# One hand-loaded activation table for logarithm and exponential, low-rank products moved into a norm, output biases added by VectorE

## The chip, the cores and the metric

One core of one Trainium2 chip runs the whole program. The metric is device time in microseconds (us); the kernel before has a median of 2971.61 us in 3 runs (2967.3 to 2972.8).

## What is computed

The reference is a chain of six residual blocks on x (4 x 256 x 256, float32) with a context of 4 x 4096 x 192, each behind a layer norm: a cross attention with the 32 largest scores of each row, whose result modulates a convolution (s4d) and a gelu feed-forward (called mlp here); a rotary self attention; a feed-forward with quantised weights and low-rank additions; a full cross attention to the context; a latent attention with three branches; a mixture of 16 experts.

```
x = x + L0_xattn(layernorm(x), ctx, ...)      # ends in: h = gelu(h @ W1 + b1) @ W2 + b2; layernorm(xt + h)
x = x + L0_attn(layernorm(x), ...)
x = x + L0_ffn(layernorm(x), ...)             # W is fake_quant(W); + 2 * (x @ A.T) @ B.T; + b
x = x + L1_xattn(layernorm(x), ctx, ...)
x = x + L1_attn(layernorm(x), ...)
x = x + L1_ffn(layernorm(x), ...)
```

The low-rank terms are folded into the weights ahead of use: with `delta = 2 * A.T @ B.T`, the weight of the feed-forward is the quantised weight plus delta.

## The kernel before, in words

The 1024 tokens lie as 8 tiles of 128 partitions x 256 values (`m.x`). The program is a row of stages, one per block or part of one. A stage writes out a list of instructions for each engine by hand, in the order in which that engine will run them, with semaphores between the lists; all engines meet at a stage's end. So the order of work is the order of the code, engine by engine.

The stages that the change touches, in order of time:

- `convolution_stage` (780 to 815 us of the span). SP issues the loads of the convolution's matrix, of both feed-forwards' weights (`ffn_loads`, `mlp_loads`). VectorE multiplies the spectra (`conv_z`, L1247 to L1253). PE turns the factors A (L1193), ScalarE copies them (`conv_aT`, L1227), PE makes eight low-rank products into two banks `conv_dp` (L1204, L1208), each of which ScalarE scales into `film_delta` (L1231); behind them in PE's list stand the convolution's own products (`conv_bp`, L1217), which VectorE modulates (L1259, L1262).
- `norm_stage` with the name norm_ffn (815 to 832). VectorE takes statistics of all 8 tiles, ScalarE the square root (L241), VectorE normalises tile by tile (L205), PE turns the tile (L234), ScalarE copies it to `xnT` (L259).
- `film_mlp_stage` (832 to 938). `first_products` and `gelus` fill `mlp_hT`; in `second_products` PE makes for each tile a one-row matmul with the bias (L1652) and eight products (L1654), and behind tile t the turn of the normalised tile t - 2 (L1721). VectorE adds the tile to `y`, and two norms follow tile by tile (`out` and `b`): VectorE's statistics (`measure_tile`, L1686, L1688), ScalarE's `root_tile`, VectorE's `normalise_tile` (L1712), the turn, ScalarE's `copy_tile` (L1727). Ahead of the tiles VectorE quantises the weights of the other feed-forward and adds `delta`, after GpSimd's maximum over partitions.
- `rotary_attention_stage` (938 to 1108), 16 groups of heads; five of eight output tiles are finished inside the loop, and `root_tile` with them; the rest follows at the end.
- `ffn_stage` (1108 to 1179), the same helpers as the mlp, one norm.
- `context_attention_stage` (1179 to 2260), 16 windows, and then for each of the 8 tiles eight output products (L2169), one norm, a turn, a copy.

A norm by tiles takes its root as the exponential of minus half the logarithm:

```
def root_tile(nc, act, n, t, eps):
    act.wait_ge(n.var_ready, t + 1)
    nc.scalar.activation(n.logs[:, t:t + 1], n.agg[:, t, 1:2], ACT.Ln, bias=eps).then_inc(n.log_done, 1)
    act.wait_ge(n.log_done, t + 1)
    nc.scalar.activation(n.rstd[:, t:t + 1], n.logs[:, t:t + 1], ACT.Exp, scale=-0.5).then_inc(n.rstd_ready, 1)
```

In the kernel before the tables of ScalarE are loaded by instructions that the build puts in itself, ahead of a function that the table then present does not hold; they have no line of their own and carry that of the function (L1693 for the logarithm, L1695 for the exponential).

Of the kernel before, what the change touches and what calls it, by code (L numbers as in the profile page):

```python
# [141 lines left out]

def norm_stage(nc, name, m, src, out_tok=None, gain_cols=None, bias_cols=None, rms=False, turn=True, loads=None,
               gain_landed=None, kept=None):
# [3 lines left out]
    with Stage(nc, name) as st:  # L148
# [12 lines left out]
        with nc.Block() as block:  # L161
# [996 lines left out]
def convolution_stage(nc, m, a, kf, zf, fo, y, k_mlp, f, delta):  # L1158
# [5 lines left out]
    with Stage(nc, "conv") as st:  # L1164
# [4 lines left out]
        ap_, dp = st.ps("ap", [RANK, 2, BANK]), st.ps("dp", [P, 2, BANK])  # L1169
        aT = st.sb("aT", [RANK, DC + HC, P])  # L1170
        a_ready, a_done, d_ready, d_done = st.sem("a_ready"), st.sem("a_done"), st.sem("d_ready"), st.sem("d_done")
# [6 lines left out]
        with nc.Block() as block:  # L1178
# [7 lines left out]
            def _(pe):  # L1186
# [9 lines left out]
                for n in range(8):  # L1196
                    if n == 0:
                        pe.wait_ge(a_done, 1)
                    if n == 4:
                        pe.wait_ge(a_done, 3)  # L1200
                    if n >= 2:
                        pe.wait_ge(d_done, n - 1)
                    if n < 4:
                        ins = nc.tensor.matmul(dp[:, n % 2, :], aT[:, n // 2, :], f.b1l[:, n % 2 * BANK:(n % 2 + 1) * BANK],  # L1204
                                               start=True, stop=True)
                    else:
                        for c in range(2):
                            ins = nc.tensor.matmul(dp[:, n % 2, c * D:(c + 1) * D], aT[:, DC + 2 * (n - 4) + c, :],  # L1208
                                                   f.b2l[:], start=True, stop=True)
                    ins.then_inc(d_ready, 1)  # L1210
# [12 lines left out]
            def _(act):  # L1223
                for r in range(3):
                    n = min(4, DC + HC - 4 * r)
                    act.wait_ge(a_ready, r + 1)
                    nc.scalar.copy(aT[:, 4 * r:4 * r + n, :], ap_[:, r % 2, 0:n * P].rearrange("r (c p) -> r c p", c=n)  # L1227
                                   ).then_inc(a_done, 1)
                for n in range(8):
                    act.wait_ge(d_ready, n + 1)  # L1230
                    nc.scalar.mul(delta[:, n // 4, n % 4 * BANK:(n % 4 + 1) * BANK], dp[:, n % 2, :],  # L1231
                                  LORA).then_inc(d_done, 1)
                act.wait_ge(d_done, 8)
# [32 lines left out]
class MlpKeep:  # L1266

    def __init__(self, st):
        self.w1, self.w2 = st.sb("mlp_w1", [P, DC, HID]), st.sb("mlp_w2", [P, HC, D])  # L1270
        self.b1, self.b2 = st.sb("mlp_b1", [P, HC]), st.sb("mlp_b2", [1, D])
# [8 lines left out]
def mlp_loads(a, k, sp):  # L1280
# [6 lines left out]
    sp.dma_start(k.b2[:], a["L0_xattn_b2"].rearrange("(o d) -> o d", o=1)).then_inc(k.landed, 16)  # L1287
# [42 lines left out]
def rotary_attention_stage(nc, m, k):  # L1330
# [7 lines left out]
    with Stage(nc, "self") as st:  # L1338
# [26 lines left out]
        with nc.Block() as block:  # L1365
# [220 lines left out]
            def _(act):  # L1586
# [60 lines left out]
def second_products(nc, pe, m, k, hT, yp, y_ready, y_done, r):  # L1647
    for t in range(NT):
# [1899 lines left out]
```

## Time and profile before

| what | us |
|---|---|
| median of 3 runs | 2971.61 |
| lowest, highest run | 2967.3, 2972.8 |
| the profiled execution, its own time | 2968.29 |
| span of the profiled execution | 2966.1 |
| busy: PE, VectorE, ScalarE, GpSimd | 2483.4, 1566.1, 1164.0, 862.0 |

The profile is one execution. PE is TensorE's matmuls, PEld its weight loads, DVE VectorE, ACT ScalarE, POOL GpSimd, SP the engine that issues the loads. Busy time is a sum over the span and says nothing of what waits for what; the timeline of an engine shows, behind each group of instructions, how long the engine sat idle before it and what ended that (`[1.96 <-ACT ctx_e_rstd L1695]`).
### The profile page before, as it was taken

The numbers are of one execution on the slowest core, as the hardware profiler recorded it, in microseconds if no ns is written. First come the engines' busy times: TensorE is split into PE (matmuls) and PEld (weight loads), VectorE is DVE, ScalarE is ACT, GpSimd is POOL, SyncE is SP. The second block draws the span as 40 slices with busy tenths as digits, with TensorE's granted clock in tenths as the row PEclk, the third lists the DMA queues.
The fourth block names the chain that finished last, engine by engine and source line by source line (L and its number), as shares of the span: only waits on it lengthen the run. The fifth ranks groups of instructions, "written<-read, shape, count | busy, mean of one in ns | idle before, by whom it ended". The sixth has DMA issues, their size and how long they took to land. (4 is left out here: it accounts for less than half of the span.)

```text
span 2966.1 us, 59257 instructions
## 1 busy us (share of the span) xinstructions
PE 2483.4 (84%) x24588; PEld 1684.5 (57%) x24588; DVE 1566.1 (53%) x3390; ACT 1164.0 (39%) x1455; POOL 862.0 (29%) x485
## 2 busy tenths in 40 slices
PE   6686867476877878799999999999995889988398
PEld 3254544243445655467776766776754477777276
DVE  3989898977443541344444444444514444543532
ACT  3565656524254245244333443334433133332111
POOL 0334343301000000166565565656670100000000
PEclk8587777677787989999999999999996899999599
DMA  3012111010210000200100100100002000000452
GB/s 116 1 33 56 53 56 51 1 48 1 70 41 1 2 2 20 60 1 2 44 2 2 44 1 2 27 18 1 1 1 88 0 3 3 3 3 3 172 213 100
DMA packets 63300, 99.69 MB, mean 34 GB/s; under 512 B 8055, under 2 KB 48778, under 8 KB 58684
## 3 DMA queue, kind: packets, MB, share of 16 engines
q1 hardware_dynamic: 62844, 95.76, 10.4%
q8 instruction: 199, 3.26, 0.5%
q14 instruction: 65, 0.53, 0.1%
q0 software_dynamic: 192, 0.13, 0.0%
HBM read 94.76 MB, written 1.05 MB: 32 GB/s over the span
## 5 line engine op out<-in xcount | busy, mean ns | idle before, releaser
L2029 POOL TENSOR_TENSOR ctx_total<-ctx_total,ctx_pT 128x1024 f32<-128x1024 f32 x240 | 565.0, 2354 | 349.8 <-ACT ctx_pT L2236 348.0
L2236 ACT ACTIVATE ctx_pT<-ctx_work 128x1024 f32<-128x1024 f32 x256 | 262.2, 1024 | 543.0 <-PE ctx_work L2076 537.1
L2196 DVE TENSOR_REDUCE ctx_tops<-ctx_sc 128x1 f32<-128x512 f32 x512 | 329.3, 685 | 272.6 <-PE ctx_sc L2117 268.1
L2048 PE MATMUL ctx_acc<-ctx_pT,ctx_v 128*64 128x256 f32 x2048 | 277.5, 392 | 1.2 <-DVE ctx_o_all L2184 1.1
L2076 PE MATMUL ctx_work<-ctx_qT,ctx_kT 64*128 64x256 f32 x2048 | 264.4, 378 | 0.0
L516 DVE MAX8 keep_xn<-topk_s 128x8 f32<-128x128 f32 x1024 | 226.4, 278 | 29.0 <-ACT topk_s L700 28.3
L2076 PEld LDWEIGHTS ctx_work<-ctx_qT,ctx_kT 64*128 64x128 f32 x2048 | 197.0, 189 | 34.1
L2104 PEld LDWEIGHTS ctx_proj<-ctx_wv,ctx_ctxR 64*128 64x128 f32 x3072 | 191.1, 189 | 19.6 <-DVE ctx_v L2208 13.0
L2104 PE MATMUL ctx_proj<-ctx_wv,ctx_ctxR 64*128 64x128 f32 x3072 | 195.5, 274 | 7.0 <-DVE ctx_v L2208 4.8
L2090 PE MATMUL ctx_proj<-ctx_ctxR,ctx_wk 64*128 64x256 f32 x1536 | 192.2, 384 | 3.8 <-ACT ctx_kTb L2242 2.9
L429 PE MATMUL topk_work<-topk_kT,topk_qT 32*128 32x512 f32 x512 | 195.3, 856 | 0.0
L386 POOL TENSOR_TENSOR topk_s<-topk_s 128x1024 f32<-128x1024 f32 x60 | 141.8, 2378 | 167.7 <-DVE topk_s L604 165.5
L2048 PEld LDWEIGHTS ctx_acc<-ctx_pT,ctx_v 128*64 128x64 f32 x2048 | 124.2, 136 | 114.2 <-issue 61.1
L2208 DVE COPY ctx_v<-ctx_proj 128x1024 f32<-128x1024 f32 x64 | 78.2, 1222 | 207.5 <-PE ctx_proj L2104 207.5
L604 DVE SCALAR_TENSOR_TENSOR topk_s<-topk_s,keep_xn,topk_e 128x1024 f32<-128x1024 f32 x128 | 155.0, 1279 | 35.1 <-ACT topk_e L729 19.6
L2090 PEld LDWEIGHTS ctx_proj<-ctx_ctxR,ctx_wk 64*128 64x128 f32 x1536 | 147.9, 190 | 28.4 <-ACT ctx_kTb L2242 7.2
L426 PE MATMUL topk_work<-topk_hide,topk_pick 32*128 32x512 bf16 x256 | 66.6, 514 | 110.4 <-ACT topk_s L700 104.4
L700 ACT COPY topk_s<-topk_work 128x1024 f32<-128x1024 f32 x128 | 125.1, 1010 | 83.0 <-PE topk_work L429 44.2
L729 ACT ACTIVATE topk_e<-topk_s,topk_shift 128x2048 f32<-128x2048 f32 x64 | 126.4, 1999 | 15.1 <-DVE topk_s L604 14.0
L426 PEld LDWEIGHTS topk_work<-topk_hide,topk_pick 32*128 32x128 bf16 x256 | 14.0, 104 | 193.6 <-ACT topk_s L700 180.6
L384 POOL TENSOR_TENSOR topk_s<-topk_s 128x1024 f32<-128x1024 f32 x28 | 65.9, 2354 | 175.8 <-DVE topk_s L604 175.8
L453 PE MATMUL topk_acc<-topk_ctx,keep_xn 128*128 128x192 f32 x512 | 106.9, 360 | 11.4 <-ACT keep_xn L737 11.4
(557 smaller groups left out, 4251.8 us busy)
## 6 DMA issues: line engine op xcount, KB each, us to landing
moe_w<-in_moe_w_dram SPq DMA_DIRECT2D x32, 1024.0 KB, 7.5
topk_ctxc<-in_ctxT_dram SPq DMA_DIRECT2D x64, 192.0 KB, 3.0
topk_ctx<-in_ctx_dram SPq DMA_DIRECT2D x4, 3072.0 KB, 13.8
ctx_ctxR<-in_ctxT_dram SPq DMA_DIRECT2D x64, 192.0 KB, 3.7
film_mlp_w<-in_L_xattn_W_dram SPq DMA_DIRECT2D x2, 1024.0 KB
branches_vw<-in_lat_ws_dram SPq DMA_DIRECT2D x1, 1536.0 KB, 6.7
branches_v<-in_lat_ww_dram SPq DMA_DIRECT2D x1, 1536.0 KB, 14.1
keep_x<-in_x_dram SPq DMA_DIRECT2D x1, 1024.0 KB, 5.3
```

What stands on the lines that cost most here:

```text
L386: nc.gpsimd.tensor_tensor(sa, sa, slot(u, 1)[:, quarter(c)], ALU.add).then_inc(added, 1)
L429: ins = nc.tensor.matmul(work[:, r % 2, x, :], qT[h, q * P:(q + 1) * P], kT[h, n * BANK:(n + 1) * BANK], start=False, stop=True)
L516: ins = v.max(cand[:, x, 8 * c:8 * c + 8], slot(u, x)[:, c * W:(c + 1) * W])
L604: v.scalar_tensor_tensor(out=sx, in0=sx, scalar=top[:, u % 2, x, K_TOP - 1:K_TOP], in1=e_quarter(u, x, c), op0=ALU.is_ge, op1=ALU.mult).th ...
L729: nc.scalar.activation(e_half(u, x, half), slot(u, x)[:, half * HALF:(half + 1) * HALF], ACT.Exp, bias=shift[:]).then_inc(e_ready, 1)
L2029: ins = nc.gpsimd.tensor_tensor(sums, sums, p, ALU.add)
L2048: ins = nc.tensor.matmul(acc[H2[e], 0:T], v[:, slot, g, e * CD:(e + 1) * CD], pT[:, s % PS, e, j, :], start=(g == 0), stop=(g == KT_N - 1))
L2076: ins = nc.tensor.matmul(work[:, e, j * T:(j + 1) * T], kT[H2[e], slot, g * P:(g + 1) * P], qT[H2[e], slot, :], start=False, stop=(j == 1))
L2090: ins = nc.tensor.matmul(proj[:, x, cols], wk[H2[x], k, pair * P:(pair + 1) * P], ctxR[H2[x], c, k, cols], start=(k == 0), stop=(k == CK - 1))
L2104: ins = nc.tensor.matmul(proj[:, x, cols], ctxR[H2[x], s // 2, k, cols], wv[H2[x], k, pair * P:(pair + 1) * P], start=(k == 0), stop=(k == ...
L2196: nc.vector.tensor_reduce(tops[:, k, w // TPB:w // TPB + 1], sc[:, (2 * w + e) % 3, :], X, ALU.max).then_inc(max_free, 1)
L2236: nc.scalar.activation(pT[:, s % PS].rearrange("p e j t -> p e (j t)"), work[:], ACT.Exp).then_inc(p_ready, 1)
```

## The change

Three things. First, ScalarE loads one table set that holds both logarithm and exponential by hand, once in each of the four stages with a norm by tiles: behind the gelus of the mlp and of the feed-forward, behind the value copies of the rotary attention, and behind the windows of the context attention. The automatic loads ahead of each L1693 and L1695 are no longer there: ScalarE's list has 23 loads instead of 99. Second, two of the eight low-rank products stay in the convolution's stage, and six (`n` from 2 to 7) go into the norm behind it, ahead of the turns on PE, four of their copies ahead of the square root and two behind it; the buffers live as long as both stages. PE waits for all three copies of the turned factors before the first product. Third, the output biases of the mlp and the feed-forward are loaded to all 128 partitions and added by VectorE to the 8 tiles at once, and the one-row matmul of each tile goes.

On PE, from the turned factors (conv_ap) over the low-rank products (conv_dp, then lowrank_dp) and the convolution's products (conv_bp) to the first turn of the norm, the list before was:

```order
L1193 MATMUL conv_ap<-keep_ident,attn_ffn_hold 16x128 x10
L1204 MATMUL conv_dp<-attn_ffn_hold,conv_aT 128x512 x4
L1208 MATMUL conv_dp<-attn_ffn_hold,conv_aT 128x256 x8
L1217 MATMUL conv_bp<-conv_z,conv_fb 128x512 x16
L1178 UNCONDITIONAL_BRANCH
L223 UNCONDITIONAL_BRANCH
L228 UNCONDITIONAL_BRANCH
L228 ISA
L234 MATMUL norm_ffn_turned<-keep_ident,norm_ffn_normed 128x128 x2
```

and with the change it is:

```order
L1228 MATMUL conv_ap<-keep_ident,attn_ffn_hold 16x128 x10
L156 MATMUL lowrank_dp<-attn_ffn_hold,film_aT 128x512 x2
L1240 MATMUL conv_bp<-conv_z,conv_fb 128x512 x16
L1213 UNCONDITIONAL_BRANCH
L250 UNCONDITIONAL_BRANCH
L156 MATMUL lowrank_dp<-attn_ffn_hold,film_aT 128x512 x2
L160 MATMUL lowrank_dp<-attn_ffn_hold,film_aT 128x256 x8
L258 UNCONDITIONAL_BRANCH
L258 ISA
L264 MATMUL norm_ffn_turned<-keep_ident,norm_ffn_normed 128x128 x2
```

Six products moved from ahead of the convolution's products to the head of the norm's list.

On ScalarE, over the same stretch (film_delta is a copy of a product, norm_ffn_std the square root, keep_xnT the copy of a turned tile), before:

```order
L1227 COPY conv_aT<-conv_ap 16x512 x2
L1227 COPY conv_aT<-conv_ap 16x256
L1231 ACTIVATE film_delta<-conv_dp 128x512 x8
L1178 UNCONDITIONAL_BRANCH
L238 UNCONDITIONAL_BRANCH
L241 ACT_TABLE_LOAD
L241 ACTIVATE norm_ffn_std<-norm_ffn_var,norm_ffn_eps 128x8
```

and now:

```order
L1250 COPY film_aT<-conv_ap 16x512 x2
L1250 COPY film_aT<-conv_ap 16x256
L167 ACTIVATE film_delta<-lowrank_dp 128x512 x2
L1213 UNCONDITIONAL_BRANCH
L268 UNCONDITIONAL_BRANCH
L167 ACTIVATE film_delta<-lowrank_dp 128x512 x4
L274 ACT_TABLE_LOAD
L274 ACTIVATE norm_ffn_std<-norm_ffn_var,norm_ffn_eps 128x8
L167 ACTIVATE film_delta<-lowrank_dp 128x512 x2
```

The load of the square root's table stood first in the norm and now stands behind four copies.

On ScalarE at the start of the rotary attention (self_v is the copy of the values, self_shift the shift that PE's first scores read), before:

```order
L1727 COPY keep_xnT<-mlp_turned 128x2x128 x2
L1750 UNCONDITIONAL_BRANCH
L1585 UNCONDITIONAL_BRANCH
L1605 COPY self_v<-self_acc 128x2x4x16 x16
L1596 CAST self_shift<-self_S 128x256
L1591 ACTIVATE self_pT<-self_S 128x1536
```

and now:

```order
L1747 COPY keep_xnT<-mlp_turned 128x2x128 x2
L1770 UNCONDITIONAL_BRANCH
L1605 UNCONDITIONAL_BRANCH
L1625 COPY self_v<-self_acc 128x2x4x16 x16
L1631 ACT_TABLE_LOAD
L1616 CAST self_shift<-self_S 128x256
L1611 ACTIVATE self_pT<-self_S 128x1536
```

The hand load stands between the last value copy and the first shift.

The diff, cut to its core:

```diff
+def delta_product(nc, pe, f, r, n):
+    if n >= 2:
+        pe.wait_ge(r.d_done, n - 1)
+    if n < 4:
+        ins = nc.tensor.matmul(r.dp[:, n % 2, :], r.aT[:, n // 2, :], f.b1l[:, n % 2 * BANK:(n % 2 + 1) * BANK],
+                               start=True, stop=True)
+    else:
+        for c in range(2):
+            ins = nc.tensor.matmul(r.dp[:, n % 2, c * D:(c + 1) * D], r.aT[:, DC + 2 * (n - 4) + c, :], f.b2l[:],
+                                   start=True, stop=True)
+    ins.then_inc(r.d_ready, 1)
...
+def delta_copy(nc, act, r, n):
+    act.wait_ge(r.d_ready, n + 1)
+    nc.scalar.mul(r.delta[:, n // 4, n % 4 * BANK:(n % 4 + 1) * BANK], r.dp[:, n % 2, :], LORA).then_inc(r.d_done, 1)
...
@@ norm_stage, PE
                     return
+                if low_rank is not None:
+                    for n in range(2, 8):
+                        delta_product(nc, pe, *low_rank, n)
                 pe.sem_inc(turned_ready, 2)
@@ norm_stage, ScalarE
+                if low_rank is not None:
+                    for n in range(2, 6):
+                        delta_copy(nc, act, low_rank[1], n)
                 act.wait_ge(var_ready, 1)
                 nc.scalar.activation(std[:], var[:], ACT.Sqrt, bias=epst[:, 0:1]).then_inc(std_ready, 1)
+                if low_rank is not None:
+                    for n in range(6, 8):
+                        delta_copy(nc, act, low_rank[1], n)
@@ convolution_stage, PE (the loop over n in range(8) goes)
+                pe.wait_ge(a_done, 3)
+                for n in range(2):
+                    delta_product(nc, pe, f, r, n)
                 pe.wait_ge(landed, 16)
@@ mlp_loads, and the same for f.b2 in ffn_loads
-    sp.dma_start(k.b2[:], a["L0_xattn_b2"].rearrange("(o d) -> o d", o=1)).then_inc(k.landed, 16)
+    sp.dma_start(k.b2[:], a["L0_xattn_b2"].partition_broadcast(P)).then_inc(k.landed, 16)
@@ rotary_attention_stage, ScalarE
                     values_copied(n)
+                nc.scalar.preload_act_table_set("natural_log_exp_and_others")
                 act.wait_ge(eps_set, 1)
                 shifted(0)
@@ second_products
-        nc.tensor.matmul(out, m.ones[0:1, :], k.b2[:], start=True, stop=False)
         for f in range(HC):
-            ins = nc.tensor.matmul(out, hT[:, f, t * P:(t + 1) * P], k.w2[:, f, :], start=False, stop=(f == HC - 1))
+            ins = nc.tensor.matmul(out, hT[:, f, t * P:(t + 1) * P], k.w2[:, f, :], start=(f == 0), stop=(f == HC - 1))
@@ film_mlp_stage, ScalarE (ffn_stage the same)
                 gelus(nc, act, k, hT, hp, h_ready, h_done)
+                nc.scalar.preload_act_table_set("natural_log_exp_and_others")
@@ film_mlp_stage, VectorE
                 link(v.tensor_tensor(m.x[:], m.x[:], k.off[:].unsqueeze(1).broadcast_to([P, NT, D]), ALU.add))
+                link(v.tensor_tensor(y[:], y[:], k.b2[:].unsqueeze(1).broadcast_to([P, NT, D]), ALU.add))
                 dve.wait_ge(top_ready, 1)
@@ ffn_stage, VectorE
                 link(v.memset(eps[:], EPS))
+                link(v.tensor_tensor(m.x[:], m.x[:], f.b2[:].unsqueeze(1).broadcast_to([P, NT, D]), ALU.add))
@@ context_attention_stage, ScalarE
                 over_windows(act, window)
+                nc.scalar.preload_act_table_set("natural_log_exp_and_others")
```

## Rows read from the trace of the kernel before

**Rows 1.** Grouped lines of ScalarE: line, operation, tiles, count | busy us, mean ns

```profile
L1695 ACT ACT_TABLE_LOAD x40 | 51.3, 1283 | 0.7
...
L2236 ACT ACTIVATE ctx_pT<-ctx_work 128x1024 f32<-128x1024 f32 x256 | 262.2, 1024 | 543.0 <-PE ctx_work L2076 537.1 <-POOL ctx_total L2029 5.9
...
L2242 ACT COPY ctx_kT<-ctx_proj 128x1024 f32<-128x1024 f32 x64 | 64.8, 1012 | 37.3 <-PE ctx_proj L2090 37.3
```

**Rows 2.** Timeline, end of the context attention: start us, us, engine [idle before]

```profile
2227.22 7.93 PE L2169 MATMUL ctx_work<-ctx_wo,ctx_o_all 128*128 128x256 f32 x24 [2.41 <-DVE ctx_o_all L2184]
...
2242.11 0.44 PE L1721 MATMUL ctx_sc<-keep_ident,keep_xn 128*128 128x128 f32 x2 [0.95 <-DVE keep_xn L1712]
...
2242.38 1.89 PE L2169 MATMUL ctx_work<-ctx_wo,ctx_o_all 128*128 128x256 f32 x8
...
2243.49 1.28 ACT L1695 ACT_TABLE_LOAD   x1
...
2245.02 0.41 DVE L1712 TENSOR_SCALAR keep_xn<-keep_x,ctx_e_agg,ctx_e_rstd 128x256 f32<-128x256 f32 x1 [1.96 <-ACT ctx_e_rstd L1695]
...
2259.74 0.37 ACT L1727 COPY keep_xnT<-ctx_sc 128x256 f32<-128x256 f32 x1 [0.69 <-PE ctx_sc L1721]
```

**Rows 3.** Timeline of the second feed-forward, a tile's bias and products, and its end

```profile
1152.23 0.69 PE L1652 MATMUL ffn_yp<-attn_ffn_hold,keep_ones 1*128 1x256 f32 x2
...
1152.86 3.72 PE L1654 MATMUL ffn_yp<-attn_ffn_hold,ffn_hT 128*128 128x256 f32 x16
...
1174.38 0.38 PE L1721 MATMUL ffn_turned<-keep_ident,keep_xn 128*128 128x128 f32 x2
...
1178.76 0.37 ACT L1727 COPY keep_xnT<-ffn_turned 128x256 f32<-128x256 f32 x1 [0.69 <-PE ffn_turned L1721]
```

**Rows 4.** Timeline of the mlp stage: one tile on PE, the last tiles

```profile
908.44 0.69 PE L1721 MATMUL mlp_turned<-keep_ident,keep_xn 128*128 128x128 f32 x2 [3.06 <-DVE keep_xn L1712]
...
909.06 1.21 PE L1652 MATMUL mlp_yp<-film_mlp_b,keep_ones 1*128 1x256 f32 x2
...
931.20 0.18 DVE L1688 BATCH_NORM_AGGREGATE mlp_b_agg<-mlp_b_stats 128x2 f32<-128x6 f32 x1
...
936.20 0.41 DVE L1712 TENSOR_SCALAR keep_xn<-keep_x,mlp_b_agg,mlp_b_rstd 128x256 f32<-128x256 f32 x1 [2.97 <-ACT mlp_b_rstd L1695]
```

**Rows 5.** Timeline of the convolution stage, ScalarE, PE and VectorE

```profile
782.77 0.84 ACT L1227 COPY conv_aT<-conv_ap 16x512 f32<-16x512 f32 x2 [0.28 <-PE conv_ap L1193]
...
783.09 7.19 PE L1204 MATMUL conv_dp<-attn_ffn_hold,conv_aT 16*128 16x512 f32 x8
...
785.20 0.60 ACT L1231 ACTIVATE film_delta<-conv_dp 128x512 f32<-128x512 f32 x1 [1.58 <-PE conv_dp L1204]
...
791.67 0.69 DVE L1253 TENSOR_TENSOR conv_z<-conv_part 128x512 f32<-128x512 f32 x1
...
797.04 16.51 PE L1217 MATMUL conv_bp<-conv_z,conv_fb 128*128 128x512 f32 x32
```

**Rows 6.** Timeline of the norm behind the convolution, ScalarE

```profile
815.50 1.28 ACT L241 ACT_TABLE_LOAD   x1 [17.76 <-PEq L1178]
...
823.36 0.30 ACT L241 ACTIVATE norm_ffn_std<-norm_ffn_var,norm_ffn_eps 128x8 f32<-128x8 f32 x1 [6.58 <-DVEq L184]
```

**Rows 7.** Windows: stretch, us, busy us of engines, PEclk, DMA share, GB/s

```profile
783.00:797.00 14.00, 14.00 (x25) 7.59 (x24) 8.96 (x13) 4.79 (x9) 0.00 (x0) 0.50 0.68 226
...
880.00:927.00 47.00, 34.44 (x97) 24.35 (x96) 11.46 (x33) 31.25 (x44) 0.00 (x0) 0.71 0.00 0
```

**Rows 8.** Timeline of the mlp stage, VectorE's wait for the maximum

```profile
843.60 0.17 DVE L1792 TENSOR_SCALAR mlp_scale<-mlp_top 128x2 f32<-128x2 f32 x1 [3.98 <-POOL mlp_top L1758]
```

**Rows 9.** Timeline of the rotary attention's start, PE

```profile
954.60 0.29 PE L1454 MATMUL self_S<-self_shift,self_pick 32*128 32x256 bf16 x4 [1.01 <-ACT self_shift L1596]
```

**Rows 10.** Timeline of the rotary attention's end, VectorE and ScalarE

```profile
1094.54 0.41 DVE L1712 TENSOR_SCALAR keep_xn<-keep_x,self_c_agg,self_c_rstd 128x256 f32<-128x256 f32 x1 [5.30 <-ACT self_c_rstd L1695]
...
1107.86 0.37 ACT L1727 COPY keep_xnT<-self_S 128x256 f32<-128x256 f32 x1 [0.97 <-PE self_S L1721]
```

More of the change, by code:

```diff
@@ L140, in _, with __init__ @@
                 sp.wait_ge(stored, 16)
+class LowRank:
+    def __init__(self, st, short):
+        self.aT, self.delta = st.sb("aT", [RANK, DC + HC, P]), st.sb("delta", [P, 2, DC * HID])
+        self.dp = short.ps("dp", [P, 2, BANK])
+        self.d_ready, self.d_done = st.sem("d_ready"), st.sem("d_done")
+def delta_product(nc, pe, f, r, n):
[12 more added lines that the diff above has]
+    nc.scalar.mul(r.delta[:, n // 4, n % 4 * BANK:(n % 4 + 1) * BANK], r.dp[:, n % 2, :], LORA).then_inc(r.d_done, 1)
 def norm_stage(nc, name, m, src, out_tok=None, gain_cols=None, bias_cols=None, rms=False, turn=True, loads=None,
-               gain_landed=None, kept=None):
+               gain_landed=None, kept=None, low_rank=None):
     with Stage(nc, name) as st:
@@ L1168, in convolution_stage @@
         bp = st.ps("bp", [P, 4, BANK])
[L1169 to L1171 removed]
+        ap_ = st.ps("ap", [RANK, 2, BANK])
+        a_ready, a_done = st.sem("a_ready"), st.sem("a_done")
         landed, step = st.sem("landed"), st.sem("step")
@@ L1195, in _ @@
                         ins.then_inc(a_ready, 1)
[L1196 to L1210, printed above, removed]
+                pe.wait_ge(a_done, 3)
+                for n in range(2):
+                    delta_product(nc, pe, f, r, n)
                 pe.wait_ge(landed, 16)
@@ L1223, in _ @@
             def _(act):
[L1224 to L1227, printed above, removed]
+                for q in range(3):
+                    n = min(4, DC + HC - 4 * q)
+                    act.wait_ge(a_ready, q + 1)
+                    nc.scalar.copy(r.aT[:, 4 * q:4 * q + n, :], ap_[:, q % 2, 0:n * P].rearrange("r (c p) -> r c p", c=n)
                                    ).then_inc(a_done, 1)
[L1229 to L1233, printed above, removed]
+                for n in range(2):
+                    delta_copy(nc, act, r, n)
             @block.vector
@@ L1826, in __init__ @@
         self.b1l, self.b2l = part(HID, rows=RANK), part(D, rows=RANK)
-        self.b1, self.b2 = part(HC), part(D, rows=1)
+        self.b1, self.b2 = part(HC), part(D)
         self.landed, self.lora_landed = st.sem("landed"), st.sem("lora_landed")
@@ L2257, in _ @@
                 over_windows(act, window)
+                nc.scalar.preload_act_table_set("natural_log_exp_and_others")
                 act.wait_ge(eps_set, 1)
@@ L3424, in front_part @@
                 y, k = sf.sb("y", [P, NT, D]), MlpKeep(sf)
-                delta = sf.sb("delta", [P, 2, DC * HID])
-                convolution_stage(nc, m, a, kf, zf, fo, y, k, f, delta)
-                norm_stage(nc, "norm_ffn", m, y, gain_cols=k.cols[:, 0, :], bias_cols=k.cols[:, 1, :],
-                           gain_landed=(k.landed, MLP_LOADS))
-                film_mlp_stage(nc, m, a, k, f, s, y, delta)
+                with Stage(nc, "lowrank") as short:
+                    r = LowRank(sf, short)
+                    convolution_stage(nc, m, a, kf, zf, fo, y, k, f, r)
+                    norm_stage(nc, "norm_ffn", m, y, gain_cols=k.cols[:, 0, :], bias_cols=k.cols[:, 1, :],
+                               gain_landed=(k.landed, MLP_LOADS), low_rank=(f, r))
+                film_mlp_stage(nc, m, a, k, f, s, y, r)
             rotary_attention_stage(nc, m, s)
```

10 lines of the change are left out of this document (5 added, 5 removed).

## Prediction

> **What bounds the kernel now.** I read the grouped lines of ScalarE first, to see where table loads stand at all; then the timeline of the stages that the change touches, engine by engine, to see which wait ends last in each; then the granted clock of those stretches. Most of the span, the two large context attentions and the experts, is left as it is. The lines show 40 loads ahead of an exponential, 1283 ns each [rows 1], and as many of the same length ahead of a logarithm, 103 us of ScalarE's time. That is no forecast, since what a load costs depends on who waits behind it.
>
> The reader is to see four different situations. In the last tiles of the context attention the token norm is bound by ScalarE: the load for the exponential ends, the exponential runs, VectorE has sat idle 1.96 us for it, and PE turns the tile only after that [rows 2]. In the second feed-forward PE runs without a gap and the loads lie beside it until the last tile [rows 3]. In the first feed-forward (mlp) the loop goes from VectorE to PE and back: PE waits 3.06 us for VectorE's normalised tile, VectorE then waits for PE, and ScalarE is on time except in the last two tiles [rows 4]. In the convolution PE first works through eight low-rank products, one after the other, before the convolution's own products [rows 5].
>
> The sum is made against the profiled execution, 2968.29 us; the median of the three runs, 2971.61, stands 3.3 us above it.
>
> **The change part by part.**
>
> *Low-rank products.* The eight products run from 783.09 to 797.04, 1.74 us each; the convolution's products follow at 797.04 for 16.51 us, although VectorE had its last input ready at 791.67 + 0.69 = 792.4 and the first half earlier [rows 5]. Six products leave this place: 6 x 1.74 = 10.5 us. The new wait asks for all three copies of the turned factors before product 0 and not for the first alone; the last two end at 782.77 + 0.84 = 783.61 [rows 5], 0.5 us after that product starts now: gain 10.0. The second half's input (792.4) comes before PE needs it (first half about 787 to 796), so it does not take back the gain. In the norm, ScalarE idles from the end of its load to the square root at 823.36 [rows 6], and PE until after it. There the six products stand ahead of the turns, and ScalarE makes four copies, then loads the square-root table, then takes the root, which VectorE's chain waits for. At the pace of the rows (1.74 us a product, since the clock stayed at 0.50, the 1.2 GHz level, through all these 16-row products [rows 7]), copies 2 to 5 end about 2.7 + 3 x 1.74 = 7.9 us after the stage's start at about 815.5, where the load of [rows 6] now starts, so at 823.4 in the old time scale; the load, which was hidden at 815.50, now ends at 824.7, and the root is 1.3 us late. Products 6 and 7 end at about 825.9, as the first normalised tile arrives. Cost +1.3 (bounds: 0 if PE keeps the 2.4 GHz level that it had at the end of the convolution, +10 if nothing overlaps). Sum of this part: -8.7.
>
> *Biases.* Eight one-row matmuls (two passes each) leave PE's list in either feed-forward. In the second one a bias takes 0.63 us from its start to that of the products [rows 3], and PE is the bound: 8 x 0.63 = -5.0. In the mlp, five of the eight take 0.63, and three, at the lower clock, 1.15: the one at 909.06 is 1.21 long [rows 4], and the products start 0.06 before its end, as they do in [rows 3]. Sum -6.6. VectorE gets one 128x2048 addition more in each; it falls into a wait of 3.98 us for GpSimd's maximum in the mlp [rows 8], and in the other into VectorE's wait for PE's first tile, while PE works through all of the stage's first products. If the cover were gone, each would cost less than that first wait is long. The broadcast loads of 128 KB end with the other loads of the convolution, long before anyone waits for them.
>
> *Tables, context attention.* PE's first three tiles end at 2227.22 + 7.93 = 2235.15. A tile at PE's own pace is a turn (2242.11 to 2242.38) and eight products (1.89): 2.16 us [rows 2]; now two loads and two functions stand in the chain of every tile. Five tiles more: 2246.0. What follows the last product is read from the other feed-forward: from 1174.38 to the end of the last copy, 1178.76 + 0.37, is 4.75 us, of which one load, 1.28, goes [rows 3]: 3.5. End 2249.5 against 2259.74 + 0.37 = 2260.1: -10.6. The hand load there falls into an idle stretch of ScalarE: 0.
>
> *Tables, second feed-forward.* PE-bound, so only that one load: -1.3.
>
> *Tables, mlp.* Nothing in the loop. At the end, the last tile's statistics are ready at 931.20 + 0.18; logarithm and exponential take 0.3 + 0.2, so the last normalisation starts at about 932.0, not 936.20 [rows 4]: -4.2.
>
> *Tables, rotary attention.* Its hand load stands between the value copies and the first shift, for which PE already waits 1.01 us [rows 9]: +1.3 (bounds 0, if a load of the set already there costs nothing, and 1.28). The four roots inside the loop I count at nothing: the timeline has PE wait there for VectorE's division, and without that cover they would give a load or less. At the end, VectorE's fifth normalisation waits 5.30 us for ScalarE and holds up the last division by about a microsecond; three more tiles follow, each with two loads on ScalarE [rows 10]. Without loads VectorE sets the pace. With the division a microsecond earlier (it now starts right behind that normalisation), three additions with their statistics of about 1.1 us and two normalisations of about 0.4 follow, then half a microsecond for the last root and 1.6 for normalisation, turn and copy: in all some 8.2 from 1093.9 to 1102.5 with the gaps between. The stage ends now at 1107.86 + 0.37 [rows 10]: -5.7.
>
> On the price of a load the trace shows 1.28 us and nothing beside it: in [rows 2] the load at 2243.49 ends at 2244.77, and VectorE's normalisation, which needs the exponential behind that load, starts at 2245.02, 0.25 us on. The Trainium skill, "ScalarE: Activation LUTs", What ACT_TABLE_LOAD costs, adds about 1.38 us of drain to the 1283 ns at every switch to another set. By that the hand load in the rotary attention would cost up to 2.66 and the sum would be an estimated 1.4 us smaller. The rows show no such drain, so I go by 1.28.
>
> Sum: -8.7 - 5.0 - 6.6 - 10.6 - 1.3 - 4.2 + 1.3 - 5.7 = -40.8, so 2927.5 for an execution like the profiled one, and 2930.8 beside the median. I say **2930 us**.
>
> **The rivals.**
>
> *The clock of the mlp loop.* From 880 to 927 the granted clock was 0.71, between its levels [rows 7]: five tiles in 47 us. At 2.4 GHz throughout, a tile would be 3.06 + 0.3 + 3.6 = 7.0 us (products as in [rows 3]), 35 us: 12 less instead of the 4.7 counted for these five biases, 2923. At 1.2 GHz throughout it would be 3.06 + 0.7 + 7.1 = 10.9, 54 us: 7 more, 2942. Less work between the same gaps speaks for the lower clock, a busy stretch that is still as long as the gap or longer speaks against it.
>
> *Low-rank work given back.* If the six products do not fit beside the norm's statistics, because VectorE's first normalisation waits for PE's signal behind them, the 8.7 us are lost: 2939. For it: the root now stands behind four copies and a load. Against: almost 8 us of idle PE and ScalarE ahead of the root [rows 6].
>
> *The loads are not dropped.* If automatic loads still stood ahead of each function, the tables' 20.5 us would not come: 2951. The order of ScalarE's list speaks against it, with 23 loads instead of 99.
>
> *Slower.* From the rotary attention to the context attention, exponentials now read the shared table. If a function from it took longer, the 256 of the context attention [rows 1] would pay, in a chain in which PE waits for each, and 16 of the rotary attention. At 272 of them the whole gain is gone at 40.8 / 272 = 0.15 us each; at 0.2 us more each, a fifth of 1024 ns, it costs 54 us: 2984. Against it: a plain copy of the same 128x1024 shape takes 1012 ns, an exponential 1024 [rows 1], so the time follows the elements and not the function.
>
> **How the numbers follow.** The sum as worked out 0.65, with its own range 2924 to 2937; full clock in the mlp loop 0.08, low clock 0.08; low-rank work given back 0.10; loads not dropped 0.04; slower exponentials 0.03; the rest, 0.02, for no visible change. The range 2920 to 2942 takes in the first four. Two thousandths, 6 us, is about what a measurement of this kernel can tell from no change; all cases but the last two are further below than that: faster 0.95, same 0.02, slower 0.03.
>
> **What would show it.** Right: 23 loads on ScalarE; the convolution's products starting near 787 and ending near 803; the context attention's last eight tiles some 2.2 us apart, with VectorE waiting for PE and not for ScalarE; no one-row matmul in either feed-forward; the root in the norm behind a visible load. Wrong: tiles of the context attention still above 3 us apart, exponentials of 128x1024 above 1.03 us, the six products ending after the first normalised tile by more than 2 us, or a mlp loop that takes 47 us or more for its last five tiles.

## The result, and the profile after

| what | before | after |
|---|---|---|
| median, us | 2969.45 (4 runs, 2962.39 to 2972.8) | 2915.18 (4 runs, 2913.98 to 2921.2) |
| profiled execution, its span | 2968.29, 2966.1 | 2913.98, 2912.0 |
| busy: PE, VectorE, ScalarE, GpSimd | 2483.4, 1566.1, 1164.0, 862.0 | 2446.0, 1570.4, 1068.1, 860.8 |

The ratio is 0.9824, 95% interval 0.9801 to 0.9848. The forecast was 2930, 2920 to 2942: the change is faster, as said, clear of the scatter though by less than 2%. It gained 54 us and not 41, so the time lies below the range.

Both spans are cut at the same places, the first instruction of each stage (a memset of VectorE in most), and the durations compared. The forecast is the prediction's sum by stage:

| stretch | before | after | difference | forecast |
|---|---|---|---|---|
| ahead of the convolution (not touched) | 780.9 | 778.3 | -2.6 | 0 |
| convolution | 34.67 | 24.68 | -10.0 | -10.0 |
| norm | 17.28 | 17.28 | 0.0 | +1.3 |
| mlp | 105.41 | 84.31 | **-21.1** | -10.8 |
| rotary attention | 170.47 | 171.33 | **+0.9** | -4.4 |
| second feed-forward | 70.89 | 62.68 | -8.2 | -6.3 |
| context attention | 1084.89 | 1073.56 | -11.3 | -10.6 |
| the rest (not touched) | 701.59 | 699.86 | -1.7 | 0 |

Two stages are off, in opposite directions: the mlp by 10.3 us, the rotary attention by 5.3.

In the convolution, two low-rank products are left and the convolution's own start behind them; the other six stand at the head of the norm (timeline of PE, to be read against [rows 5]):

```profile
781.13 3.77 PE L156 MATMUL lowrank_dp<-attn_ffn_hold,film_aT 16*128 16x512 f32 x4 [0.50 <-ACT film_aT L1250]
784.84 16.12 PE L1240 MATMUL conv_bp<-conv_z,conv_fb 128*128 128x512 f32 x32
802.94 1.95 PE L156 MATMUL lowrank_dp<-attn_ffn_hold,film_aT 16*128 16x512 f32 x4 [1.99 <-PEq L1213]
804.73 5.77 PE L160 MATMUL lowrank_dp<-attn_ffn_hold,film_aT 16*128 16x256 f32 x16
```

On ScalarE in the norm [rows 6], the load now follows four copies and no longer stands at the stage's start, yet the root behind it still waits 1.75 us for VectorE, so the load costs nothing:

```profile
807.74 1.28 ACT L274 ACT_TABLE_LOAD   x1
...
810.77 0.30 ACT L274 ACTIVATE norm_ffn_std<-norm_ffn_var,norm_ffn_eps 128x8 f32<-128x8 f32 x1 [1.75 <-DVEq L211]
```

In the mlp [rows 4] the one-row matmul is gone, PE's wait of 3.06 us is as it was, but only the first looped tile is slow (5.31 us of products); from the next turn on a tile has 3.62, and the turns follow each other 6.95 us apart (timeline of PE, and VectorE's last normalisation, which waits 0.30 where it waited 2.97):

```profile
863.91 0.44 PE L1741 MATMUL mlp_turned<-keep_ident,keep_xn 128*128 128x128 f32 x2 [3.06 <-DVE keep_xn L1732]
864.18 5.31 PE L1674 MATMUL mlp_yp<-film_mlp_w,mlp_hT 128*128 128x256 f32 x16
872.54 0.44 PE L1741 MATMUL mlp_turned<-keep_ident,keep_xn 128*128 128x128 f32 x2 [3.06 <-DVE keep_xn L1732]
872.82 3.62 PE L1674 MATMUL mlp_yp<-film_mlp_w,mlp_hT 128*128 128x256 f32 x16
879.50 0.44 PE L1741 MATMUL mlp_turned<-keep_ident,keep_xn 128*128 128x128 f32 x2 [3.06 <-DVE keep_xn L1732]
...
902.50 0.41 DVE L1732 TENSOR_SCALAR keep_xn<-keep_x,mlp_b_agg,mlp_b_rstd 128x256 f32<-128x256 f32 x1 [0.30 <-ACT mlp_b_rstd L1715]
```

The windows say why (stretch, us, busy PE, PEld, VectorE, ScalarE, GpSimd, clock). The stretch in [rows 7], 47 us at 0.71, is not cut at the tiles; from the first to the sixth turn in the loop, five whole tiles, the kernel before took 50.78 us at 0.73:

```profile
878.96:929.74 50.78, 35.48 (x101) 24.90 (x101) 14.01 (x41) 34.10 (x50) 0.00 (x0) 0.73 0.00 0
```

Now the clock is 1.00 for four of the five tiles:

```profile
872.54:900.36 27.82, 15.57 (x72) 12.53 (x73) 11.23 (x33) 5.46 (x20) 0.00 (x0) 1.00 0.00 0
922.42:931.00 8.58, 6.93 (x103) 5.57 (x104) 1.92 (x2) 1.45 (x1) 0.00 (x0) 0.50 0.01 3
```

The second of these rows is the start of the rotary attention, and it stands at 0.50. There the hand load holds up the first shift, and PE waits 2.42 us for it where it waited 1.01 [rows 9] (timeline, ScalarE and PE):

```profile
920.61 1.28 ACT L1631 ACT_TABLE_LOAD   x1
921.91 0.37 ACT L1616 CAST self_shift<-self_S 128x256 bf16<-128x256 f32 x1
...
922.42 0.40 PE L1474 MATMUL self_S<-self_shift,self_pick 32*128 32x256 bf16 x4 [2.42 <-ACT self_shift L1616]
922.59 1.09 PE L1476 MATMUL self_S<-self_qk 32*128 32x256 f32 x8
```

At the end of that stage VectorE waits 2.58 us for the fifth root and no longer 5.30 [rows 10], and the last copy follows 10.3 us behind it, where it was 13.3. To have the stage's end apart from its start, it is measured from the four normalisations ahead of that wait. They start at 1087.88 in the trace before, 20.85 us ahead of the next stage:

```profile
1087.88 1.37 DVE L1712 TENSOR_SCALAR keep_xn<-keep_x,self_c_agg,self_c_rstd 128x256 f32<-128x256 f32 x4
```

With the change they start at 1060.75, 15.15 us ahead of it (timeline, VectorE and ScalarE):

```profile
1060.75 1.37 DVE L1732 TENSOR_SCALAR keep_xn<-keep_x,self_c_agg,self_c_rstd 128x256 f32<-128x256 f32 x4
1064.70 0.41 DVE L1732 TENSOR_SCALAR keep_xn<-keep_x,self_c_agg,self_c_rstd 128x256 f32<-128x256 f32 x1 [2.58 <-ACT self_c_rstd L1715]
...
1075.03 0.37 ACT L1747 COPY keep_xnT<-self_S 128x256 f32<-128x256 f32 x1 [0.34 <-PE self_S L1741]
```

In the second feed-forward a tile, turn to turn, takes 3.67 us; [rows 3] has one of 4.49 (1152.23 + 4.49 is the next bias). In the context attention it is 1.95, and PE waits for nobody in these five tiles, where [rows 2] shows a wait (timeline of PE, and ScalarE's last copy):

```profile
1120.17 0.38 PE L1741 MATMUL ffn_turned<-keep_ident,keep_xn 128*128 128x128 f32 x2
1120.39 3.62 PE L1674 MATMUL ffn_yp<-attn_ffn_hold,ffn_hT 128*128 128x256 f32 x16
1123.85 0.38 PE L1741 MATMUL ffn_turned<-keep_ident,keep_xn 128*128 128x128 f32 x2
...
2186.49 8.14 PE L2193 MATMUL ctx_work<-ctx_wo,ctx_o_all 128*128 128x256 f32 x24 [2.41 <-DVE ctx_o_all L2208]
2194.47 0.38 PE L1741 MATMUL ctx_sc<-keep_ident,keep_xn 128*128 128x128 f32 x2
2194.69 1.89 PE L2193 MATMUL ctx_work<-ctx_wo,ctx_o_all 128*128 128x256 f32 x8
2196.42 0.38 PE L1741 MATMUL ctx_sc<-keep_ident,keep_xn 128*128 128x128 f32 x2
...
2207.05 0.37 ACT L1747 COPY keep_xnT<-ctx_sc 128x256 f32<-128x256 f32 x1 [0.34 <-PE ctx_sc L1741]
```

The grouped lines of ScalarE hold 23 table loads, and the exponentials of the context attention are as long as in [rows 1]:

```profile
L2260 ACT ACTIVATE ctx_pT<-ctx_work 128x1024 f32<-128x1024 f32 x256 | 262.2, 1024 | 542.5 <-PE ctx_work L2100 536.7 <-POOL ctx_total L2053 5.9
```

### The profile page after: what moved, and what is told of

Same layout as the page of the kernel before. It is cut to its first block and busy times, and to the rows that moved or that the text cites. A ratio compares the mean times of both kernels' runs of the same rounds, so it can differ in the third digit from the quotient of the medians.

```text
span 2912.0 us, 59117 instructions
## 1 busy us (share of the span) xinstructions
PE 2446.0 (84%) x24556; PEld 1668.5 (57%) x24556; DVE 1570.4 (54%) x3392; ACT 1068.1 (37%) x1379; POOL 860.8 (30%) x485
## 5 line engine op out<-in xcount | busy, mean ns | idle before, releaser
L2260 ACT ACTIVATE ctx_pT<-ctx_work 128x1024 f32<-128x1024 f32 x256 | 262.2, 1024 | 542.5 <-PE ctx_work L2100 536.7
L465 PE MATMUL topk_work<-topk_kT,topk_qT 32*128 32x512 f32 x512 | 187.3, 822 | 0.0
L489 PE MATMUL topk_acc<-topk_ctx,keep_xn 128*128 128x192 f32 x512 | 107.2, 361 | 11.4 <-ACT keep_xn L773 11.3
```

The source lines that it names most:

```text
L465: ins = nc.tensor.matmul(work[:, r % 2, x, :], qT[h, q * P:(q + 1) * P], kT[h, n * BANK:(n + 1) * BANK], start=False, stop=True)
L2260: nc.scalar.activation(pT[:, s % PS].rearrange("p e j t -> p e (j t)"), work[:], ACT.Exp).then_inc(p_ready, 1)
```

## The experiments

Theory for the rotary attention: the hand load costs more than its length, since the longer wait lets TensorE's clock fall. For the mlp there were two: one-row products are what held the clock down, or the clock depends on the waits, that is on how long a tile is and how the loop is entered. Each run has its stages cut in the same way. "Turns" is the time from the first to the sixth turn in the mlp's loop, five tiles, with its granted clock; the columns of one kernel come from one trace. The median is of the timed runs; one_row, full_row, later_entry, full_row_filled and before_filled were timed once, so that they are read by stage.

| kernel | conv. | norm | mlp | rotary | second ff | context | turns, clock | median |
|---|---|---|---|---|---|---|---|---|
| before | 34.67 | 17.28 | 105.41 | 170.47 | 70.89 | 1084.89 | 50.78, 0.73 | 2969.45 |
| after | 24.68 | 17.28 | 84.31 | 171.33 | 62.68 | 1073.56 | 36.45, 0.95 | 2915.18 |
| after_again | 24.66 | 17.29 | 84.32 | 171.35 | 62.70 | 1073.68 | 36.45, 0.95 | 2916.77 |
| tables_only | 34.61 | 17.28 | 101.00 | 168.68 | 69.01 | 1070.28 | 50.73, 0.73 | 2947.32 |
| biases_only | 34.78 | 17.27 | 95.92 | 169.94 | 64.46 | 1086.05 | 42.36, 0.81 | 2953.11 |
| lowrank_only | 24.74 | 17.28 | 101.41 | 170.76 | 70.89 | 1084.75 | 46.93, 0.81 | 2949.98 |
| no_rot_load | 24.67 | 17.29 | 84.31 | 164.60 | 62.64 | 1073.05 | 36.45, 0.95 | 2908.88 |
| one_row | 23.94 | 17.21 | 99.74 | 165.54 | 62.66 | 1067.32 | 48.25, 0.78 | 2910.3 |
| full_row | 25.58 | 18.07 | 100.47 | 165.56 | 62.66 | 1073.32 | 51.27, 0.67 | 2931.39 |
| later_entry | 25.51 | 18.07 | 84.39 | 164.62 | 62.64 | 1070.09 | 34.76, 1.00 | 2909.1 |
| gap_filled | 23.96 | 17.21 | 83.74 | 164.52 | 62.65 | 1073.21 | 34.76, 1.00 | 2912.6 |
| full_row_filled | 24.65 | 17.28 | 85.83 | 166.57 | 62.60 | 1070.26 | 36.93, 1.00 | 2915.33 |
| before_filled | 34.83 | 17.28 | 93.57 | 172.03 | 70.98 | 1081.09 | 38.88, 1.00 | 2956.28 |
| warm_norm | 25.56 | 20.84 | 90.29 | 166.11 | 62.68 | 1073.38 | 43.96, 0.77 | 2914.64 |

**The change once more.** The same program, for a second trace.

> The changed kernel once more, for a second trace of the same program. If the state in which TensorE's clock enters the mlp's loop is fixed by the program, the mlp takes 84.3 again with one slow tile, and the rotary attention 171.3 with 2.42 us of waiting for the shift and scores of 1.09 us. If it changes from one execution to the next, the mlp comes out anywhere from 84 to 96 and part of the gain is chance. The whole 2915, with some 10 us of scatter from the stretch ahead of the convolution and the context attention.

Every stage from the convolution on repeats to 0.12 us, the mlp to 0.01. The span is 11.8 us longer (2923.8), and 11.7 of it lie ahead of the convolution, 790.0 for 778.3. So the scatter of whole times (2914.45 to 2925.78 here) says little about the stages, and the 2.6 us that the result's table shows ahead of the convolution can't be called a gain. This reads two traces; that the mlp comes out the same in every execution is not shown. The ratio is 0.9844 (0.9821 to 0.9866).

**The three parts alone, on the kernel before.** tables_only adds the four `preload_act_table_set` lines; biases_only has the bias hunks; lowrank_only has the low-rank hunks.

> The kernel before with the four hand loads alone. By the prediction's terms: context attention 10.6 less, second feed-forward 1.3 less, mlp 4.2 less (its last five tiles still 47 us, clock near 0.71), rotary attention 4.4 less; 2948 in all. By the theory that the hand load in the rotary attention lets TensorE's clock fall there: that stage 0 to 1 us more, 2953 in all. By the theory that the mlp's clock follows from where the loads stand, not from the bias products: the mlp loses some 12 us more, 2937 or so.

> The kernel before with the biases on VectorE alone. By the prediction's terms: 11.6 less, 2957. By the theory that the one-row products made the clock of the mlp loop fall: its last five tiles take 35 us instead of 47 here too, the mlp is some 17 us shorter, the second feed-forward 5 to 7, 2945 in all. By the theory that the clock there only depends on when the stage begins or on the other parts of the change: the mlp 6.6 less and its clock near 0.7.

> The kernel before with the low-rank products moved alone. By the prediction: convolution 10.0 less, norm 1.3 more, nothing else, 2960. From the changed kernel's own profile: convolution 10.1 less, norm 0.0. If the clock of the mlp depended on what runs ahead of it, its last five tiles would leave 47 us here, by up to 12.

Ratios to before: 0.9938 (0.9911 to 0.9964), 0.9949 (0.9927 to 0.9971), 0.9944 (0.9916 to 0.9973). By stage, tables_only has the mlp's tail (-4.4) and five tiles at the old clock, and in the rotary attention -1.8 where -4.4 was expected; biases_only brings 9.5 in the mlp, between the two expectations; lowrank_only, whose mlp is instruction for instruction that of before, shortens it by 4.0. Neither mlp theory comes out pure: alone, the parts bring the mlp 4.4 + 9.5 + 4.0 = 17.9, together 21.1. In biases_only the loop has the same products as in the changed kernel, yet it stays at 0.81. Its first wait, with a table load still in VectorE's way, is longer; whether that is the reason was not tested (timeline of PE):

```profile
878.79 0.69 PE L1720 MATMUL mlp_turned<-keep_ident,keep_xn 128*128 128x128 f32 x2 [4.23 <-DVE keep_xn L1711]
```

In the rotary attention of tables_only the end gains what it gains in the changed kernel (15.07 us from the four normalisations on, for 20.85), and what lies ahead of them is 4.0 us longer than before. PE waits 2.42 us for the first shift here too (timeline of PE):

```profile
955.19 0.29 PE L1454 MATMUL self_S<-self_shift,self_pick 32*128 32x256 bf16 x4 [2.42 <-ACT self_shift L1596]
```

**Without the rotary hand load.** On the changed kernel; the mlp's load of the same table stands ahead of it, with no other table in between.

```diff
                     values_copied(n)
-                nc.scalar.preload_act_table_set("natural_log_exp_and_others")
                 act.wait_ge(eps_set, 1)
```

> The changed kernel without the hand load in the rotary attention (the same table is there from the mlp's end on). If the load costs its 1.28 us and nothing more: 2913.9. If its wait is what lets the clock fall in the first groups and what makes the body of that stage 6.8 us longer: the first scores take 0.62 and not 1.09 us, the stage is 5 to 8 us shorter than in the changed kernel, 2908 or so. If the body's slowness has another cause, the stage stays within 2 us of 171.

The stage loses 6.73 us, 1.28 for the load and 5.4 for what it set off. PE's wait is back at 1.01, the scores take 0.62 for 1.09, and the clock is 1.00 (timeline of PE, then a window):

```profile
920.83 0.29 PE L1474 MATMUL self_S<-self_shift,self_pick 32*128 32x256 bf16 x4 [1.01 <-ACT self_shift L1616]
920.94 0.62 PE L1476 MATMUL self_S<-self_qk 32*128 32x256 f32 x8
```

```profile
920.83:930.00 9.17, 7.40 (x178) 5.70 (x182) 3.37 (x5) 2.21 (x3) 0.21 (x1) 1.00 0.01 3
```

The other stages agree with the changed kernel's to 0.5 us, so the 6.73 are this load's. What was not tried is the same wait without a load. This version has the lowest median here, 2908.88, ratio 0.9806 (0.9775 to 0.9836), though the interval overlaps that of the changed kernel. It is the base of the kernels that follow.

**What holds the mlp's clock: rows, length, entry, wait.** The first two put one matmul per tile ahead of the mlp's products, with 1 or 128 rows; the third puts four once, ahead of the loop; the fourth puts six per tile into PE's wait. They all write to a PSUM bank that is free by then.

one_row (full_row has `hT[:, 0, 0:P], k.w2[:, 0, :]` for its operands):

```diff
         out = yp[:, t % 2, 0:D]
+        if hp is not None:
+            nc.tensor.matmul(hp[:, t % 2, 0:D], m.ones[0:1, :], k.w2[0:1, 0, :], start=True, stop=True)
```

gap_filled (later_entry has four such matmuls ahead of the loop over tiles):

```diff
         if t >= LAG:
+            if hp is not None:
+                for f in range(6):
+                    nc.tensor.matmul(hp[:, f % 4, 0:D], hT[:, f, t * P:(t + 1) * P], k.w2[:, f, :], start=True, stop=True)
             turn_tile(nc, pe, m, r, t - LAG)
```

> The changed kernel without the rotary hand load, with a one-row matmul per tile put back in the mlp, into a PSUM bank that nobody reads; the bias stays on VectorE, the automatic loads stay away. If few rows are what lets the clock fall: the loop is back at a granted clock near 0.7, tiles of some 9.5 us, the mlp 84.3 + 5 (eight times 0.63) + 12 = 101. If not: every tile 0.6 longer and the clock as it was, the mlp about 89.

> The same with one 128-row matmul of the same 256 columns in the same place. If few rows are what lets the clock fall, it does not fall here: tiles of about 7.4 us, the mlp 84.3 + 8 x 0.45 = 88. If it is the length of a tile (where the waits of the loop come to lie for the clock) that decides, this loop, about as long per tile as the one with one row, shows slow tiles as well: the mlp 93 to 101.

> The same kernel with four 128-row matmuls once, ahead of the mlp's loop, so that the loop itself is unchanged and is entered 1.8 us later. If the loop's own content decides the clock: one slow tile as before, the mlp 84.3 + 1.8 = 86. If the moment of entry decides: another number of slow tiles, each 1.7 us longer, the mlp up to 95.

> The same kernel with six 128-row matmuls per tile in the place where TensorE waits 3.06 us for VectorE's normalised tile in the mlp. If the wait is what lets the clock fall: all tiles at 2.4 GHz, waits down to about 0.4 us, no slow tile, the mlp 84.3 - 1.7 = 82.6 and 2907 in all. If the clock falls for the draw of the whole, not for the wait: more slow tiles, the mlp above 90.

The theory of the few rows falls: the full-row matmul makes the loop as slow as the one-row one, even slower. At the full clock it takes 0.43 us from its start to the products', 3.4 us in eight tiles, and the mlp is 16.2 us longer than its base's. The entry, that is the state in which PE comes to the loop, matters as well: later_entry is 0.1 us longer than its base, 1.8 us of added work that the loop, now without a slow tile, gives back all but 0.1. And with the wait filled, no tile is slow. The windows of the five tiles, of full_row and of later_entry:

```profile
872.45:923.72 51.27, 35.97 (x101) 28.00 (x101) 14.02 (x41) 6.83 (x25) 0.00 (x0) 0.67 0.00 0
```

```profile
871.01:905.77 34.76, 19.47 (x91) 15.66 (x91) 14.01 (x41) 6.83 (x25) 0.00 (x0) 1.00 0.00 0
```

gap_filled as a whole (0.9824, 0.9789 to 0.986) can't be told from its base. Its mlp gains 0.6 us where 1.7 were expected: the loop gave the 1.7, but the way to its first turn was 1.4 longer.

These kernels do not all reach the mlp alike, although their code up to it is the same. Convolution and norm took some 25.5 and 18.07 us in full_row and later_entry, 23.95 and 17.21 in one_row and gap_filled. The comparison holds within each pair as well: five tiles in 51.27 us against 34.76, and in 48.25 against 34.76.

**Is it the wait?** full_row with the wait filled, and the kernel before with the wait filled, biases and automatic loads in place.

> full_row with six 128-row matmuls per tile in the wait for VectorE's normalised tile. If a longer tile by itself makes the clock fall: the mlp stays at 93 to 100. If it is the wait inside the tile: no slow tile, 84.3 - 1.7 + 8 x 0.43 = 86, some 14 less than full_row.

> The kernel before, with its one-row bias products and automatic loads, and the same six matmuls per tile in the wait. If the 12 us that the prediction's sum left in the mlp loop stood there for the clock that falls in the wait: five tiles in 37 to 38 us instead of 47, all at 2.4 GHz, the mlp 95 to 96. If the one-row products or the loads themselves hold the clock down: the mlp stays near 105, or above by what the extra matmuls take at the lower clock.

Both come out on the side of the theory of the wait, before_filled with five tiles in 38.88 us where 37 to 38 were expected and the mlp 1.4 to 2.4 us under its 95 to 96. With the added matmul the mlp was 16.2 us longer; with the wait filled the loop is at 1.00 and the mlp 14.6 shorter. The kernel before is 11.8 us shorter in the mlp for work that nobody reads. Windows of the five tiles in full_row_filled, then in before_filled, and a tile of the latter (timeline of PE):

```profile
873.48:910.41 36.93, 34.58 (x161) 28.97 (x161) 14.02 (x41) 6.84 (x25) 0.00 (x0) 1.00 0.00 0
```

```profile
883.38:922.26 38.88, 36.52 (x161) 28.66 (x161) 14.02 (x41) 34.09 (x50) 0.00 (x0) 1.00 0.00 0
```

```profile
887.93 2.75 PE L1659 MATMUL mlp_hp<-film_mlp_w,mlp_hT 128*128 128x256 f32 x12
891.16 0.44 PE L1724 MATMUL mlp_turned<-keep_ident,keep_xn 128*128 128x128 f32 x2 [0.47 <-DVE keep_xn L1715]
891.53 0.69 PE L1652 MATMUL mlp_yp<-film_mlp_b,keep_ones 1*128 1x256 f32 x2
```

VectorE's normalised tile comes at the same distance as ever; the wait of 3.06 is now 2.75 of work and 0.47 of waiting, and the tile's products take 3.72 us, as in [rows 3].

**Filling the norm's gaps.** Small matmuls on the identity ahead of the norm's turns, one behind each and five at the end, to keep the clock up for the mlp's first products. PE now also waits for all eight copies ahead of the turns.

```diff
                     for n in range(2, 8):
                         delta_product(nc, pe, *low_rank, n)
+                    for n in range(8):
+                        nc.tensor.matmul(turned[:, 1, D:D + P], m.ident[:], m.ident[:], start=True, stop=True)
+                    pe.wait_ge(low_rank[1].d_done, 8)
...
+                        if low_rank is not None:
+                            nc.tensor.matmul(low_rank[1].dp[:, 0, 0:P], m.ident[:], m.ident[:], start=True, stop=True)
+                if low_rank is not None:
+                    for n in range(5):
+                        nc.tensor.matmul(low_rank[1].dp[:, 1, 0:P], m.ident[:], m.ident[:], start=True, stop=True)
```

> The changed kernel without the rotary hand load, with small 128-row matmuls in TensorE's gaps in the norm ahead of the mlp, where the clock falls at 816.7 and comes back only at 833.7, so that the mlp's first 13.7 us run at 1.2 GHz. If the gaps let it fall: these run at 2.4 GHz, the mlp 6.9 us shorter, 77.4, and 2902 in all. If the clock falls for another reason (as in a long stretch of work): no change but the norm, 0 to 1 us longer.

A miss, and the expectation had put the low stretch some ten microseconds too late: the windows of no_rot_load have it from the norm's low-rank products on, and most of the mlp's first products at 2.4 GHz (the first two rows are the norm, the third the mlp's start):

```profile
802.77:811.97 9.20, 7.50 (x20) 4.57 (x20) 5.34 (x19) 4.94 (x8) 0.00 (x0) 0.68 0.00 1
811.97:820.06 8.09, 5.11 (x17) 2.50 (x17) 2.75 (x7) 6.09 (x16) 0.00 (x0) 0.50 0.00 0
820.06:829.70 9.64, 9.64 (x19) 4.30 (x20) 9.03 (x5) 3.92 (x5) 0.09 (x1) 0.84 0.95 272
```

So there were some 1.5 us to gain in the mlp's start, not 6.9, and much of the added work ran at the lower clock: the norm became 3.6 us longer, some 0.8 of it by its arrival, since full_row and later_entry, with the same 25.5 us of convolution, have 18.07 too. The mlp's start did run at 1.00, but the loop behind it, the same as in no_rot_load, was entered otherwise and ran at 0.77, so that the mlp took 6.0 us more (windows of warm_norm):

```profile
819.40:829.00 9.60, 9.60 (x23) 4.34 (x24) 9.03 (x5) 4.61 (x6) 0.00 (x0) 1.00 0.96 274
```

```profile
861.54:905.50 43.96, 28.66 (x91) 22.29 (x91) 14.02 (x41) 6.83 (x25) 0.00 (x0) 0.77 0.00 0
```

## Why the prediction was right in its direction and wrong in its size

- **Low-rank products.** -10.0 forecast, -10.0 measured; that it fits to the tenth is luck, as the same code took 23.94 to 25.58 us in these kernels. The +1.3 in the norm did not come, its lower bound held: the first two of the six products took 1.79 us together (802.94 to 804.73) and not 3.5, as PE came out of the convolution at 2.4 GHz. The clock fell behind them, but by then the copies were early enough for the root to wait for VectorE.
- **Biases, mlp: the step that failed.** The prediction took the five tiles' clock as it stood and counted 4.7 us for their five biases. At the full clock in both kernels five biases cost 38.88 - 34.76 = 4.1 us (before_filled against gap_filled), which is near that. But 50.78 - 38.88 = 11.9 us of the old loop were the clock's, and all but 36.45 - 34.76 = 1.7 of these went too. This is the first rival, full clock in the loop, true for four tiles of five. It was held at 0.08, as was the low clock, with an argument for either drawn from the loop's work and gaps; the runs show that the loop's content doesn't settle it. The rival was also mispriced: it took the 47 us of [rows 7] for five tiles, which were 50.78, so with its own 35 us it should have come to about 2920, the lower end of the range, and not to 2923. Nor was it the removal of the bias alone: with tables only the five tiles kept 50.73, with biases only they took 42.36, and with the low-rank products only, the loop untouched, 46.93.
- **Biases, second feed-forward.** -5.0 forecast, -6.4 measured (biases_only). PE's tile went from 4.49 to 3.67: the bias's 0.63, and 0.19 at the turn and the products on either side of it, which also start closer without a one-row matmul between. The term was a fifth too small.
- **Tables.** Context attention -10.6 forecast. From the first output product to the end of the last copy 32.89 us became 20.93, -12.0: the mechanism was right, PE is the bound, at 1.95 us a tile rather than 2.16, since without a wait the turn also hides behind the products. The stage as a whole has -11.3, as its windows differ too. Tail of the mlp -4.2 forecast, -4.4 measured (tables_only); of the second feed-forward -1.3 and -1.9. End of the rotary attention, from the four normalisations on, -5.7 forecast and -5.7 measured, -5.8 in tables_only and no_rot_load, though by another way: the last division came 0.8 us earlier and not 1, and it now waits for PE; the tiles behind it brought 4.9.
- **Rotary hand load: the second step that failed.** +1.3 forecast, with 1.28 as the upper bound; measured +6.7, and 4.0 in tables_only. The load itself was sized rightly: it ends at 921.89, and the shift starts at 921.91. The 1.38 us of drain that the Trainium skill, "ScalarE: Activation LUTs", What ACT_TABLE_LOAD costs, adds to a switch to another set do not show here, where the set is there already. Neither 1.28 nor 2.66 was its price. What was missing is the wait on PE, which rose from 1.01 to 2.42 us with the clock at 0.50 behind it.
- **Rivals.** Low-rank work was not given back; 23 loads are left, so the automatic ones were dropped; exponentials kept 1024 ns.

The differences from the convolution to the context attention sum to -49.8 us against -40.8: -10.3 in the mlp, +5.3 in the rotary attention, -1.3 in the norm, -1.9 and -0.7 in the second feed-forward and the context attention. The remaining 4.3 us of the profiled difference lie in stretches that the change does not touch. So most of the error is one thing, met twice with opposite signs: where PE waits, the clock was taken over from the old trace, and it moved. That the two errors partly cancel is luck.

Open: what exactly decides whether a given entry makes the loop slow. All loops without filled waits have the same 3.06 us of waiting (4.23 for the first in biases_only), later_entry at 1.00 and full_row at 0.67. So the wait is what lets the clock fall in this loop, since no filled one fell, but it does not settle whether it falls. The convolution, with the same code, came out between 23.94 and 25.58 us in these kernels, so TensorE arrives in different states, and which state leads to which loop was not worked out. The context attention also moved between 1067.3 and 1073.7 us in kernels that share its code.

## What to carry to other kernels

Cut two traces at the same instructions and compare by stage: two traces of the changed kernel agree in every touched stage to 0.12 us while the whole differs by 11.8. Between kernels even untouched code can differ by more, here by up to 1.6 us in the convolution and 6.4 in the context attention. Where PE waits for some microseconds once per tile, give both ends for its clock, and don't take the level of the old trace over to a loop whose timing the edit changes; a short loop with spare matmuls in the wait shows what the clock is worth. A load, copy or wait ahead of PE's next product is priced by what PE's clock does behind it, not by its length alone.

## What the runs showed of the hardware that was not expected

- One loop, instruction for instruction, ran its five tiles in 34.76, 36.45 and 43.96 us (later_entry, no_rot_load, warm_norm), by how it was entered. Three traces in which all code up to the loop's end is the same (after, after_again, no_rot_load) have 36.45 each time.
- With 0.43 us of full-row work more per tile the mlp was 16.2 us longer (full_row); 2.75 us more per tile, placed in the wait, took 14.6 of them back (full_row_filled).
- All three kernels with the wait filled had a clock of 1.00 in the loop; of the others only later_entry had. The Trainium skill, "TensorE: Matmul & The Clock Gate", A second HAM failure mode: psum-queue depth-cycling, describes a bf16 kernel whose clock swings between the two levels because TensorE idles briefly between groups of matmuls. The loops at 0.67 to 0.95 with 3.06 us of waiting per tile agree with such swings; later_entry, with the same wait and 1.00 throughout, shows none.
- A load of 1.28 us, of a table that was already there, cost 6.73 us in the changed kernel.
